# Another split of the pairs between direct and split matmuls, and a rearranged tail, in a field-attention tower

**Profiler page.** One profiled execution on the slowest core, in us unless ns is written; L12 is line 12 of the kernel. 1 busy time (PEld: TensorE's weight loads), 2 busy tenths in 40 slices (PEclk: granted clock), 3 DMA queues, 4 the chain that ended last, 5 costly groups with the idle time before them and its releaser, 6 DMA issues.

```text
span 633.2 us, 11747 instructions
## 1 busy us (share of the span) xinstructions
PE 607.7 (96%) x4697; PEld 438.5 (69%) x4697; DVE 558.4 (88%) x359; ACT 507.1 (80%) x626; POOL 231.3 (37%) x143
## 2 busy tenths in 40 slices
PE   2599999999999999999999999999999999999997
PEld 1267787877776777676766777777666777776765
DVE  3298989899999999999999999999999999999922
ACT  2278899999898888978899888978898878788732
POOL 6785688857888568887000000000000000000000
PEclk9989999999999999999999999999999999999998
DMA  2112211122113422221302000110002511002210
GB/s 63 50 30 105 76 32 30 35 105 71 34 31 108 144 74 52 51 66 34 134 2 77 22 22 23 22 41 3 2 1 77 153 42 42 22 2 80 60 46 2
DMA packets 44086, 32.68 MB, mean 52 GB/s; under 512 B 22849, under 2 KB 40385, under 8 KB 43522
## 3 DMA queue, kind: packets, MB, share of 16 engines
q1 hardware_dynamic: 39234, 14.90, 9.5%
q0 software_dynamic: 4800, 17.05, 8.6%
HBM read 20.85 MB, written 11.08 MB: 50 GB/s over the span
## 4 chain that ended last, share of the span: by engine, by line
PE 90%; issue 3%; DVE 3%; POOL 2%; ACT 1%; DMA 1%; DVEq 0%; ACTq 0%
PE pp L773 37%; PE pp L758 25%; PE pp L804 19%; PE pp L814 4%; POOL rows L330 2%; PE pp L724 2%; PE pp L857 1%; PE pp L847 1%; DVE low L413 1%; DVE prod L387 1%; DMA rows<-in_tbl_dram,ids_sb 0%; PE pp L732 0%; PE pp L865 0%; ACT fm L620 0%; DMA ids_sb<-in_ids_dram 0%
## 5 line engine op out<-in xcount | busy, mean ns | idle before, releaser
L620 ACT ACTIVATE fm<-pp,attn_b_sb 128x944 f32<-128x944 f32 (+8 forms) x384 | 311.3, 854 | 84.3 <-PE pp L758 44.4
L387 DVE TENSOR_TENSOR prod<-emb 128x2112 f32<-128x2112 f32 (+2 forms) x128 | 301.7, 2358 | 29.9 <-ACT emb L558 19.1
L413 DVE TENSOR_TENSOR low<-prod,high 128x1416 fp32r<-128x1416 f32 (+2 forms) x128 | 207.8, 1623 | 18.7 <-ACT high L612 17.7
L346 POOL DMA_INDIRECT rows<-in_tbl_dram,ids_sb x99 | 183.5, 1854 | 50.4 <-issue 28.3
L758 PE MATMUL pp<-prod,wT 128*128 128x348 f32 (+2 forms) x512 | 183.2, 480 | 3.7 <-DVE prod L387 2.5
L612 ACT ACTIVATE high<-prod 128x1416 fp32r<-128x1416 f32 (+2 forms) x128 | 178.4, 1394 | 2.6 <-DVE prod L387 2.6
L773 PE MATMUL pp<-high,w_hi 128*128 128x472 f32 (+2 forms) x384 | 168.5, 439 | 0.0
L773 PE MATMUL pp<-high,w_lo 128*128 128x472 f32 (+2 forms) x384 | 144.1, 375 | 0.0
L773 PE MATMUL pp<-low,w_hi 128*128 128x472 f32 (+2 forms) x384 | 143.8, 374 | 0.0
L758 PEld LDWEIGHTS pp<-prod,wT 128*128 128x128 f32 x512 | 92.3, 191 | 60.6 <-issue 29.7
L804 PE MATMUL pp<-fm,diag 128*32 128x264 f32 (+2 forms) x2560 | 127.8, 345 | 0.1
(11 more groups left out here) (68 smaller groups left out, 164.4 us busy)
## 6 DMA issues: line engine op xcount, KB each, us to landing
rows_scratch<-rows POOLq DMA_DIRECT2D x4, 2048.0 KB, 7.7
yrows<-rows_scratch SPq DMA_DIRECT2D x29, 256.0 KB
rows<-in_tbl_dram,ids_sb POOLq DMA_INDIRECT x132, 3.6
square_scratch<-square SPq DMA_DIRECT2D x4, 528.0 KB, 2.7
ymat<-square_scratch SPq DMA_DIRECT2D x116, 16.0 KB
rows<-in_W_top_dram SPq DMA_DIRECT2D x1, 768.0 KB, 4.8
emb<-rows_scratch SPq DMA_DIRECT2D x1, 768.0 KB, 8.1
square_scratch<-ytmp SPq DMA_DIRECT2D x1, 512.0 KB, 3.2
```

The lines of the kernel that those rows point to most:

```text
L346: pool.indirect_dma_start(out=rows[:, f, :], out_offset=None, in_=tables[f], in_offset=bass.IndirectOffsetOnAxis(ap=ids_sb[:, t, f:f + 1], ...
L387: return nc.vector.tensor_tensor(o, a, b, ALU.mult)
L413: nc.vector.tensor_tensor(low[:, s, 0:YBANKS * sh.ycols].rearrange("p (c g i) -> p c g i", c=YBANKS, g=sh.rows), split_pairs(n), high[:, s ...
L620: return nc.scalar.activation(dst, src, ACT.Relu, bias=attn_b_sb[:, 0:1])
```

**Timings so far.**

| what | value |
|---|---|
| median of 3 runs (lowest to highest) | 634.45 us (634.29 to 634.61) |
| the profiled execution's own time | 634.96 us |
| its span in the profile | 633.2 us |
| busy share of the span: PE / PEld / DVE / ACT / POOL | 96% / 69% / 88% / 80% / 37% |
| chain that ended last, by engine | PE 90%, issue 3%, DVE 3%, POOL 2%, ACT 1%, DMA 1% |
| the same by line: split L773, direct L758, score L804 | 37%, 25%, 19% |
| last copy of the scores (L644) | 607.65 to 608.26 us |
| store of the last weights (L266) issued | 611.61 us |
| last four loads of the weights (L315) issued | 614.30 us |
| result's store (L317) issued | 631.62 us |

**Task.**

```python
inner = x[:, row] * x[:, col]                        # 528 pairs of 33 fields
fm = relu(einsum('bpd,ad->bpa', inner, attn_W) + attn_b)
scores = einsum('ba,bpa->bp', gnn_feature, fm)
attn = softmax(scores, axis=1)
attn_output = einsum('bp,bpd->bd', attn, inner) * 100.0
z = concatenate([gnn_feature, attn_output], axis=1)
h = concatenate([z, r_gnn_feature], axis=1)
h = maximum(h @ W_top1 + b_top1, 0.0)                # 384 x 512
h = maximum(h @ W_top2 + b_top2, 0.0)                # 512 x 256
y = h @ W_top3                                       # 256 x 1
```

**Modification.** A full slot now gives 384 of its 528 pairs to the split matmuls (128 a bank) and 144 to the direct ones. The slots 1 to 7 of a tile, where the softmax of the tile before runs, and the last 12 of the last tile keep 354 and 174. In tile 0 the split part goes from 90 (or 84) pairs a row to 96. In the tail the last softmax reads its scores from PSUM, the y matmuls of the last rows are issued before layer 3 of the first 384 rows, ScalarE and VectorE share the ReLUs of layer 1, layer 2 of the last 128 rows is computed with rows on the partitions, its bias added by a matmul with ones, and layer 3 is a multiplication by a broadcast row of weights with a sum on VectorE, followed by a matmul that turns the column of results into a row. The output is stored in two parts.

```diff
-WHOLE = Shape(QUAD, PAIRS, 87, 118)
-RINGED = Shape(4 * QUAD, RING * HALVES, 23, 30)
-CROSSED = Shape(4 * QUAD, SIDE * HALVES, 22, 28)
+FULL = Shape(QUAD, PAIRS, 72, 128)
+EASED = Shape(QUAD, PAIRS, 87, 118)
+RINGED = Shape(4 * QUAD, RING * HALVES, 20, 32)
+CROSSED = Shape(4 * QUAD, SIDE * HALVES, 16, 32)
...
+SOFTMAX_SLOTS = range(1, 8)
...
+TAIL_BANK = 3
+LAST_BANKS = (6, 7, 0, 1)
+OUT_BANK = 2
...
+        w3_row = scores[:, 0:HID2]
+        b2_row = scores[0:1, HID2:2 * HID2]
+        weighted = expd[:, 0:HID2]
...
-            return WHOLE if n >= QUADS else CROSSED if PHASE <= n < 3 * PHASE else RINGED
+            t, k = n // QUADS, n % QUADS
+            if t == 0:
+                return CROSSED if PHASE <= n < 3 * PHASE else RINGED
+            return EASED if k in SOFTMAX_SLOTS or (t == TILES - 1 and k >= CUT) else FULL
...
+            sp.wait_ge(s_exp, TILES)
+            sp.dma_start(w3_row, AP(tensor=w3.tensor, offset=0, ap=[[0, 128], [1, HID2]])).then_inc(s_rowload, 16)
+            sp.dma_start(b2_row, b2.rearrange("(o n) -> o n", o=1)).then_inc(s_rowload, 16)
...
-            sp.wait_ge(s_mlpact, 14)
-            sp.dma_start(out.rearrange("b o -> o b"), y_sb).then_inc(s_out, 16)
-            sp.wait_ge(s_out, 16)
+            sp.wait_ge(s_mlpact, 7)
+            sp.dma_start(out[0:EARLY, :].rearrange("b o -> o b"), y_sb[:, 0:EARLY]).then_inc(s_out, 16)
+            sp.wait_ge(s_mlpact, 10)
+            sp.dma_start(out[EARLY:BATCH, :].rearrange("b o -> o b"), y_sb[:, EARLY:BATCH]).then_inc(s_out, 16)
+            sp.wait_ge(s_out, 32)
...
-                dve.wait_ge(s_sc_out, u + 1)
-                nc.vector.tensor_reduce(neg_max[:, :], scores[:, :], axis=AX, op=ALU.max,
-                                        negate=True).then_inc(s_max, 1)
+                if u < TILES:
+                    dve.wait_ge(s_sc_out, u + 1)
+                    nc.vector.tensor_reduce(neg_max[:, :], scores[:, :], axis=AX, op=ALU.max,
+                                            negate=True).then_inc(s_max, 1)
+                else:
+                    dve.wait_ge(s_scores, ALL // 2)
+                    nc.vector.tensor_reduce(neg_max[:, :], pp[:, SCX:SCX + 2, 0:PAIRS // 2], axis=mybir.AxisListType.XY,
+                                            op=ALU.max, negate=True).then_inc(s_max, 1)
...
+            for m in (1, 3):
+                dve.wait_ge(s_mlp, 8 + m)
+                nc.vector.tensor_scalar(h1[:, m * BATCH + EARLY:(m + 1) * BATCH], pp[:, LAST_BANKS[m], 0:TILE],
+                                        b1_sb[:, m:m + 1], 0.0, ALU.add, ALU.max).then_inc(s_mlpvec, 1)
+            dve.wait_ge(s_rowload, 32)
+            dve.wait_ge(s_mlp, 12)
+            nc.vector.scalar_tensor_tensor(out=weighted, in0=pp[:, OUT_BANK, 0:HID2], scalar=0.0, in1=w3_row,
+                                           op0=ALU.max, op1=ALU.mult, accum_out=y_last[:, :]).then_inc(s_last, 1)
 
...
+                if t < TILES:
+                    nc.scalar.activation(expd[:, :], scores[:, :], ACT.Exp, bias=neg_max[:, 0:1],
+                                         accum_out=total[:, 0:1]).then_inc(s_exp, 1)
+                else:
+                    nc.scalar.activation(expd[:, :].rearrange("p (c n) -> p c n", c=2), pp[:, SCX:SCX + 2, 0:PAIRS // 2],
+                                         ACT.Exp, bias=neg_max[:, 0:1], accum_out=total[:, 0:1]).then_inc(s_exp, 1)
...
-            scores_out(TILES)
...
+            for m in (0, 2):
+                act.wait_ge(s_mlp, 8 + m)
+                hidden1(EARLY, TILE, m, LAST_BANKS[m])
+            act.wait_ge(s_mlp, 13)
+            nc.scalar.activation(y_sb[:, EARLY:BATCH], pp[0:1, TAIL_BANK, 0:TILE], ACT.Copy).then_inc(s_mlpact, 1)
...
-            layer2(0, EARLY, lambda m: pp[:, m, 0:EARLY], 0)
-            layer3(0, EARLY, pp[0:1, 2, 0:EARLY], 4)
-
-            pe.wait_ge(s_mlpact, 6)
-            for m in (0, 1, 3):
-                layer1(EARLY, TILE, m, (0,))
-            pe.wait_ge(s_mlpact, 7)
-            layer1(EARLY, TILE, 2, (0,))
+                layer1(0, EARLY, m, m, (0, 1))
+            for c in range(4):
+
+                pe.wait_ge(s_mlpact, max(c + 1, 2))
+                for m in range(2):
+                    last = nc.tensor.matmul(pp[:, m, 0:EARLY], w2_sb[:, c, m * 128:(m + 1) * 128],
+                                            h1[:, c * BATCH:c * BATCH + EARLY], start=(c == 0), stop=(c == 3))
+                    if c == 3:
+                        last.then_inc(s_mlp, 1)
 
             pe.wait_ge(s_tail_rows, 16)
             pe.wait_ge(s_tail_mat, 16 * STACK)
-            pe.wait_ge(s_sc_out, TILES + 1)
+            pe.wait_ge(s_ymul, YEVENTS * (TILES - 1) + CUT_EVENTS)
             for j in range(TPARTS):
                 for c in range(YSTACKS):
-                    last = nc.tensor.matmul(pp[:, AUX - 1 + j, c * STACKED:(c + 1) * STACKED],
+                    last = nc.tensor.matmul(pp[:, TAIL_BANK + j, c * STACKED:(c + 1) * STACKED],
                                             tail_rows[:, YSTACKS * j + c, :], tail_mat[:, YSTACKS * j + c, :],
                                             start=True, stop=True)
                 last.then_inc(s_tail_y, 1)
+
+            for c in range(2):
+                pe.wait_ge(s_mlpact, 4 + c + 1)
+                last = nc.tensor.matmul(pp[0:1, OUT_BANK, 0:EARLY], w3_sb[:, c:c + 1], h2[:, c * BATCH:c * BATCH + EARLY],
+                                        start=(c == 0), stop=(c == 1))
+            last.then_inc(s_mlp, 1)
+
+            pe.wait_ge(s_exp, TILES + 1)
+            for m in range(4):
+                layer1(EARLY, TILE, m, LAST_BANKS[m], (0,))
+            pe.wait_ge(s_ones, 1)
+            pe.wait_ge(s_rowload, 32)
+            pe.wait_ge(s_mlpact, 7)
+            nc.tensor.matmul(pp[:, OUT_BANK, 0:HID2], ones[:, :], b2_row, start=True, stop=False)
+
             pe.wait_ge(s_z, YEVENTS * (TILES - 1) + CUT_EVENTS)
             pe.wait_ge(s_tail_z, TPARTS)
             for m in range(4):
-                layer1(EARLY, TILE, m, (1,))
-            layer2(EARLY, TILE, lambda m: pp[:, AUX - 1 + m, 0:TILE], 7)
-            layer3(EARLY, TILE, pp[0:1, SCX, 0:TILE], 11)
+                layer1(EARLY, TILE, m, LAST_BANKS[m], (1,))
+            for c in range(4):
+                if c % 2 == 0:
+                    pe.wait_ge(s_mlpact, 8 + c // 2)
+                else:
+                    pe.wait_ge(s_mlpvec, c // 2 + 1)
+                last = nc.tensor.matmul(pp[:, OUT_BANK, 0:HID2], h1[:, c * BATCH + EARLY:(c + 1) * BATCH], w2_sb[:, c, :],
+                                        start=False, stop=(c == 3))
+            last.then_inc(s_mlp, 1)
+            pe.wait_ge(s_last, 1)
+            nc.tensor.matmul(pp[0:1, TAIL_BANK, 0:TILE], y_last[:, :], ident[:, :], start=True, stop=True).then_inc(s_mlp, 1)
```

More of the change, by code:

```diff
@@ L41 @@
 PHASE = TILE // RINGED.rows
-SLOT_COLS = max(s.rows * s.pairs for s in (WHOLE, RINGED, CROSSED))
-SPLIT_COLS = YBANKS * max(s.ycols for s in (WHOLE, RINGED, CROSSED))
+SLOT_COLS = max(s.rows * s.pairs for s in (FULL, EASED, RINGED, CROSSED))
+SPLIT_COLS = YBANKS * max(s.ycols for s in (FULL, EASED, RINGED, CROSSED))
 AHEAD = 2
@@ L134, in field_attention_tower @@
         b2_sb = sb("b2_sb", [128, 2])
+        ones = sb("ones", [1, TILE])
+        y_last = sb("y_last", [TILE, 1])
         tail_rows = emb[1][0:STACKED, 0:TSTACKS * DIM].rearrange("p (m d) -> p m d", d=DIM)
@@ L194, in field_attention_tower @@
         s_mlpact = sem("s_mlpact")
+        s_rowload = sem("s_rowload")
+        s_ones = sem("s_ones")
+        s_mlpvec = sem("s_mlpvec")
+        s_last = sem("s_last")
         s_out = sem("s_out")
@@ L366, in _ @@
             nc.vector.memset(ring0[0][:, :, :], 0.0).then_inc(s_zero, 1)
+            nc.vector.memset(ones[:, :], 1.0).then_inc(s_ones, 1)
             dve.wait_ge(s_split_w, 2)
@@ L529, in tail_products @@
                     tail_tmp[:, j * BANK:(j + 1) * BANK].rearrange("p (b h i) -> p b h i", h=2, i=SIDE),
-                    lower(TILES - 1, row), pp[:, AUX - 1 + j, :].rearrange("p (b h i) -> p b h i", h=2, i=SIDE),
+                    lower(TILES - 1, row), pp[:, TAIL_BANK + j, :].rearrange("p (b h i) -> p b h i", h=2, i=SIDE),
                     ALU.mult).then_inc(s_tail_ymul, 1)
@@ L649, in exponentials @@
                 wait(act, s_square, t)
-                nc.scalar.activation(expd[:, :], scores[:, :], ACT.Exp, bias=neg_max[:, 0:1],
-                                     accum_out=total[:, 0:1]).then_inc(s_exp, 1)
+                if t < TILES:
[4 more added lines that the diff above has]
+                                         ACT.Exp, bias=neg_max[:, 0:1], accum_out=total[:, 0:1]).then_inc(s_exp, 1)
             high_part(0)
@@ L703, in _, with hidden1 @@
-            hidden1(0, EARLY, 0, lambda m: pp[:, m, 0:EARLY])
-            hidden2(0, EARLY, 4, lambda m: pp[:, m, 0:EARLY])
+            def hidden1(c0, n, m, bank):
```

(34 more changed lines are left out.)

**After the run.** New time over old: 0.9910, so faster.

| kernel | time, median (lowest to highest) |
|---|---|
| before | 634.37 us (633.18 to 634.70) |
| changed | 628.13 us (627.95 to 629.76) |

The ratio is 0.9910, with a 95% interval of 0.9896 to 0.9923: 6.2 us faster. The profiled execution of the changed kernel took 628.15 us and has a span of 626.35 us, 6.8 us less than the one before (633.16 us, from an execution of 634.96 us, which is 0.6 us above the median).

A forecast was written before the change was run, and what follows sets the result against it. TensorE was taken to set the pace in the main stages, with VectorE already full in the last tile. The terms 2 + 0.5 - 1 + 4 gave 5.5 us, so 629 us, range 626 to 632.5.

The forecast's parts named there:

- The tail: Last rows: y matmuls put first, scores read from PSUM, shorter last layer 2 and shared ReLUs; together about 4 us gained.
- The copy of the scores: Tail: reading the scores from PSUM drops a copy of 0.61 us and its handoff.
- sharing the ReLUs: Tail: sharing the ReLUs gives some tenths of a us.
- the start near 618: Tail: y matmuls put first start near 618, once their loads have landed, and not at 620.51.
- 1.6 for layer 2: Tail: overtaken work fills TensorE's wait for the sums, so the last layer 2 takes about 2 us, not 3.56.
- Its clock of 0.72: Tail: the clock the prediction gave for the last layer 2 of 3.56 us.
- The first tile: First tile: columns moved from direct to split save TensorE about 0.46 ns each, 2.1 us; VectorE has room.
- The second and third tile: VectorE's gaps about match its added work but lie unevenly, with only two slots of buffer; 0.5 us gained.
- The last tile: Last tile: VectorE is full already, so 13 slots cost about 1 us.

**Why the prediction came out right.**

The change made the kernel 6.2 us faster (634.37 to 628.13 us), where 5.5 was forecast. More than half of it is one move in the tail: the y matmuls of the last 48 rows go ahead of work that does not depend on them. Of the forecast's four terms the tail was wrong in its parts, the one for the second and third tile was too small, and the loss in the last tile had another place; part of the closeness is luck, as the errors go both ways.

**The tail, forecast 4 us, measured 3.6.** From the first layer 1 to the end it took 25.63 us before and 22.03 after. The order has all of it: the kernel before with the y matmuls moved up and nothing else took 630.36 us against 634.19 and had a tail of 21.8 us. As forecast, two things add up. The y matmuls start 2.4 us earlier (10.56 us after the first layer 1 and not 12.98), and the work that they overtook fills TensorE's wait for the sums. In that wait TensorE had been busy for 0.06 of 2.40 us, and the granted clock then fell to a mean of 0.54 in the last layer 2, which took 3.56 us; with it filled, by real or by idle matmuls, the clock stayed at 1.00 and the old layer 2 took 2.05 us. That is 1.5 us in the traces; idle matmuls in the wait, with the old order, brought 1.1 us by the ratio (0.4 to 1.7). The Trainium skill says in "TensorE: Matmul & The Clock Gate", section "What's actually happening", that the engine has two clocks, 1.2 and 2.4 GHz, and is put to the lower after a lack of activity; the trace of the kernel before agrees, with a granted clock of 1.00 up to the end of the wait and of 0.50 from 628 to 630 us, behind it.

Two terms of that sum were empty. The copy of the scores, 0.61 us, was counted as a gain; without it the loads of the weights were issued 6.10 us after the first layer 1 instead of 6.77, and the last one landed after 9.91 us instead of 10.47, but the y matmuls also stand behind layer 2 of the 384 rows on TensorE: they started 10.43 us after the first layer 1 without the copy, and 10.56 us with it, when moved up alone. And sharing the ReLUs was given some tenths; the rest of the new tail, the ReLUs, the new layer 2 and the row of results together, moved the tail from 21.8 to 22.0 us, since a matmul with ones for the bias (0.69 us) now stands ahead of the second half of layer 1. The size came out partly by luck: the forecast's own parts (0.61 for the copy, 2.5 for the start near 618 and not at 620.51, 1.6 for layer 2, some tenths for the ReLUs) add up to about 5 us and not to 4, and the empty ones made up for that. Its clock of 0.72 for the last layer 2 was the mean from 625 to 630 us; in layer 2 itself it was 0.54.

**The first tile, forecast 2.1 us, measured 2.4 with its new split alone** (631.80 us against 634.19; by the interval of the ratio 1.7 to 3.5 us). The reason holds: TensorE sets the pace, and a column is cheaper for it as three split passes than as a direct one, by 0.53 ns (tile 0 went from 139.73 to 137.28 us for 4608 columns moved), where the forecast had 0.46. VectorE had been idle for 12.8 us there.

**The second and third tile, forecast 0.5 us, measured 1.6.** The forecast held that VectorE's gaps "lie unevenly, and only two slots of buffer stand between", so that little of TensorE's saving comes through. That was too dark for the slots with 384 pairs: 24 of them in a row took 108.64 us instead of 110.17 in either tile, TensorE's whole saving (0.53 ns a column again). VectorE had been idle for 5.6 to 5.9 us of those 110, took the longer low parts (0.12 us each, 2.9 in all) out of that, and was still idle for 2.5. The unevenness shows in the softmax slots behind them, where VectorE had been idle for about 1 us of 34: the slots 64 to 72 took 34.84 us instead of 33.87 and the slots 96 to 104 took 34.02 instead of 33.43, with TensorE waiting 0.7 and 0.3 us for a product. So about 3.1 us were gained and half of them paid back. No run tried this part by itself; that VectorE's work is what the softmax slots wait for rests on these waits and on the runs of the last tile below.

**The last tile, forecast a loss of 1 us, measured 1.3.** The reason, that VectorE is full there, holds for the whole stretch but not slot by slot. In the 12 slots with 384 pairs TensorE ran at its own, faster pace (54.57 us against 55.26), while VectorE's low parts came every 4.63 us instead of every 4.51: before, it gained 0.10 us a slot on TensorE, and now it fell behind by 0.08. The debt was paid in the slots 20 to 23, where the softmax puts more work on VectorE: 18.86 us against 17.00. Two runs bear it out. With 354 pairs in these 12 slots the whole change took 626.78 us, 1.35 less (1.37 less in the traces, behind slot 8); and with VectorE's sums cut short, the pairs as in the whole change, 625.34 us, 2.8 less, of which 2.2 us lie in those four later slots. So this part of the change costs time; without it the change brings 7.4 us (634.19 to 626.78).

The busy share could not have told this: TensorE's row is full in the 12 slots before the change and after it, with the 354 pairs put back and with the short sums. The Trainium skill says in "Perfetto Trace Analysis", section "Identifying the Most-Contended Engine", that TensorE's busy share is a poor measure of how close it is to its limit, and VectorE's a fair one. The traces agree for TensorE, which showed 100% busy at 4.61 and at 4.55 us a slot alike. VectorE showed 98.7% both times (54.47 of 55.20 us before, 53.87 of 54.60 after): near its limit, but the share does not tell that it gained on TensorE the first time and fell behind the second.

**What to carry to other kernels.**

In a tail, first look for independent work that stands in the queue ahead of the work that the end waits for; moved behind it, it shortens the path (by 2.3 us here) and keeps TensorE's clock up (1.5 us). When work is moved between two engines that are both nearly full, count each engine's total up to the next place where one of them has extra work: buffers let the nearer engine look faster for a dozen slots, and the bill comes there. Read a pipeline's pace from the starts of one instruction per slot on each engine, not from busy shares.

**What the runs showed of the hardware.**

The clock at the start varies from execution to execution and moved the first tile by about a microsecond (139.73 us in the kernel before, 138.45 with the y matmuls moved up). Three stretches of the start of the kernel before, with the busy times of PE, PEld, DVE, ACT and POOL, then the granted clock, DMA share and GB/s:

```profile
20.00:32.00 12.00, 8.44 (x21) 3.98 (x20) 4.80 (x3) 3.30 (x4) 9.56 (x9) 0.91 0.19 49
32.00:36.00 4.00, 2.92 (x6) 1.51 (x5) 3.90 (x3) 2.17 (x2) 3.39 (x3) 0.50 0.13 33
36.00:40.00 4.00, 4.00 (x16) 2.96 (x15) 3.90 (x3) 3.00 (x4) 3.39 (x3) 0.92 0.14 33
```

The same of the kernel before with the y matmuls moved up, whose start is the same code:

```profile
20.00:32.00 12.00, 8.30 (x21) 3.52 (x19) 4.76 (x3) 3.92 (x5) 9.56 (x9) 1.00 0.17 49
32.00:36.00 4.00, 3.58 (x8) 2.39 (x9) 3.90 (x3) 2.30 (x3) 3.39 (x3) 0.58 0.11 33
36.00:40.00 4.00, 4.00 (x18) 3.07 (x18) 3.90 (x3) 3.48 (x5) 3.39 (x3) 1.00 0.12 33
```

The stretch at half clock is longer in the first, and its first eight slots took 35.1 us against 33.8 (by the starts of the low parts). A gather can do the same: in the profiled execution of the changed kernel with 354 pairs from slot 8 of the last tile, TensorE waited 1.6 us for gathered rows in the first tile, and that execution took 628.68 us, where the other three took 626.33 to 626.88. So differences of 1 us between single executions of these kernels mean little, and stretches behind the start are compared in the traces instead.
